# First chunk in two halves, compact state arrays in the downward scan, and a last batch on eight PSUM banks

### What is the reference?

```python
def block(x, W_m, v_vec, W_proj, out_scale, w1, b1, w2, b2):
    xn = layernorm(x)                                    # eps 1e-5
    r  = xn * rsqrt(mean(xn ** 2) + 1.1920929e-07)
    M  = (r @ W_m.T).reshape(B, T, k, 2, 2)
    M  = M / maximum(sqrt(sum(M ** 2, (-2, -1))), 1e-6)
    S  = prefix products: S[:, t] = M[:, t] @ ... @ M[:, 0]
    h  = (S @ v_vec).reshape(B, T, 2 * k)
    attn = xn + out_scale * (h @ W_proj.T)
    ffn  = gelu(xn @ w1 + b1) @ w2 + b2                  # exact gelu
    return x + attn + ffn
```

### What was edited?

- Chunk 0 is transposed, copied out of PSUM and multiplied by w1 in two pairs of sequences, each pair as soon as it is normalised. TensorE's opening run of products with the identity goes from 14 to 11, the one behind the first transposes from 3 to 4, and w1 is loaded before chunk 1 of x. ScalarE, not VectorE, normalises chunk 1.
- On the way down the tree, the states of every fourth token stand in an array `h4` of their own, those of every second token in `h2`, both without gaps; ScalarE copies `h4` into the even places of `h2` and `h2` into the even places of `h`. The products of the last level are written over the tree.
- The last batch uses all eight banks, four for each half of 256 tokens. Its projection runs half by half, and each half is moved out and stored in a turn of its own. For the banks to be free, the outputs of batches 1 and 2 come earlier in VectorE's list.
- The lists of calls of TensorE, ScalarE and VectorE are interleaved anew.

The diff, cut to its core (left out: counters of semaphores that shift by one, and the middle of VectorE's and of the other lists):

```diff
-WARM_UP, BRIDGE = 14, 3
+WARM_UP, BRIDGE = 11, 4
...
-        HP = [sb(f"HP{q}", [P, 2, 2, len(bs) * T // 2]) for q, bs in enumerate(GROUPS)]
...
+        HP = [sb(f"HP{q}", [P, 2, 2, len(bs) * T // 4]) for q, bs in enumerate(GROUPS)]
...
+        h4 = [sb(f"h4_{q}", [P, 2, len(bs) * T // 4]) for q, bs in enumerate(GROUPS)]
+        h2 = [sb(f"h2_{q}", [P, 2, len(bs) * T // 2]) for q, bs in enumerate(GROUPS)]
         h = [sb(f"h{q}", [P, 2, len(bs) * T + 1]) for q, bs in enumerate(GROUPS)]
...
-        LAST_BANKS = (psF[:, 0], psF[:, 1], psO[:, 0], psO[:, 1])
+        LAST_BANKS = ((psF, psO), (psT, psM))
...
-        DVE_XN, ACT_XN = (0, 1, 4, 5), (2, 3, 6, 7)
+        DVE_XN, ACT_XN = (0, 4, 5), (1, 2, 3, 6, 7)
...
+        def pair_bank(r):
+            return (psT if r == 0 else psM)[:, t_bank(0), 0:2 * P]
...
-                return LAST_BANKS[g][:, half * D:(half + 1) * D]
+                return LAST_BANKS[half][g // 2][:, g % 2, 0:D]
...
-            for j in range(NJ):
-                if j > 0:
-                    sp.dma_start(x_sb[:, j], x_v[j // NT, j % NT]).then_inc(x_loaded[j], 16)
-                if j == 1:
-                    sp.dma_start(w1_sb[:, :], w1).then_inc(w1_loaded, 16)
+            sp.dma_start(w1_sb[:, :], w1).then_inc(w1_loaded, 16)
+            for j in range(1, NJ):
+                sp.dma_start(x_sb[:, j], x_v[j // NT, j % NT]).then_inc(x_loaded[j], 16)
+                if j == 2:
                     sp.dma_start(wmT[:, :], W_m).then_inc(wm_loaded, 16)
...
+                    for half in range(NT):
+                        store_pair(sp, b, half, r)
+            for half in range(NT):
+                sp.wait_ge(y_ready[NB - 1], half + 1)
+                store_pair(sp, NB - 1, half, 1)
+            sp.wait_ge(out_stored, 16 * 2 * NT * NB)
...
+            def take_pair(r):
+
+                act.wait_ge(xT_done, r + 1)
+                nc.scalar.copy(xT[:, 0, 2 * r:2 * r + 2, 0:P],
+                               pair_bank(r).rearrange("p (g t) -> p g t", g=2)).then_inc(xT_ready, 1)
...
+            def copy_h4(q):
+                act.wait_ge(h4_ready, q + 1)
+                act.wait_ge(hs_ready, q + 1)
+                nc.scalar.copy(h2[q][:, :, 0::2], h4[q][:, :, :]).then_inc(h2_copied, 1)
+
+            def copy_h2(q):
+
+                act.wait_ge(h2_ready, q + 1)
+                act.wait_ge(h2_copied, q + 1)
+                for i in range(2):
+                    last = nc.scalar.copy(
+                        h[q][:, i, 0:len(GROUPS[q]) * T].rearrange("p (b t) -> p b t", t=T)[:, :, 2::2],
+                        h2[q][:, i].rearrange("p (b t) -> p b t", t=T // 2)[:, :, 1:])
+                last.then_inc(h_copied, 1)
+
+            def output_last(half):
+
+                act.wait_ge(turned, G * (3 + half + 1))
+                nc.scalar.copy(x_sb[:, NJ - NT + half, 0:2], LAST_BANKS[half][0][:, :, 0:D]).then_inc(y_act_ready, 1)
+
+            def store_last(half):
+                act.wait_ge(y_act_ready, half + 1)
+                store_pair(act, NB - 1, half, 0)
 
...
             std_dev(0)
             std_dev(1)
+            round_w1()
+            take_pair(0)
             std_dev(2)
-            take_xT(0)
-            round_w1()
+            normalise_x(1)
+            take_pair(1)
+            take_xT(1)
+            gelus(0)
+            squares(0)
             floors(0)
-            take_xT(1)
-            gelus(0, (0, 1))
-            squares(0)
-            gelus(0, (2, 3))
-            gelus(1, (0, 1))
+            gelus(1, (0,))
             normalise_x(2)
...
-            gelus(7)
+            gelus(7, (0, 1, 2))
+            copy_h4(0)
+            copy_h2(0)
+            gelus(7, (3,))
+            copy_h4(1)
+            copy_h2(1)
             output_last(0)
+            store_last(0)
             output_last(1)
-            store_last(0)
             store_last(1)
         @block.tensor
         def _(pe):
+            def transpose_pair(r):
+                for g in (2 * r, 2 * r + 1):
+                    wait_xn(pe, 0, g)
+                    mm = nc.tensor.transpose(pair_bank(r)[:, g % 2 * P:(g % 2 + 1) * P], xn[:, 0, g, :], ident[:, :])
+                mm.then_inc(xT_done, 1)
+
+            def ffn_in_pair(r, blocks=range(HC)):
+                pe.wait_ge(w1_loaded, 16)
+                pe.wait_ge(xT_ready, r + 1)
+                for c in blocks:
+                    mm = nc.tensor.matmul(f_bank(0, c)[:, 2 * r * P:(2 * r + 2) * P], w1_sb[:, c * P:(c + 1) * P],
+                                          xT[:, 0, 2 * r:2 * r + 2, 0:P], start=True, stop=True)
+                    if r == 1:
+                        mm.then_inc(f1_done, 1)
+
...
+                if j == 7 and 0 in blocks:
+                    pe.wait_ge(y_ready[1], 2)
+                    pe.wait_ge(y_ready[2], 2)
...
-                        first = j % NT == 0 and c == 0 and (g % 2 == 0 or b == NB - 1)
+                        first = c == 0 and (b == NB - 1 or j % NT == 0 and g % 2 == 0)
...
                 for j in range(NJ - NT, NJ):
                     pe.wait_ge(xn_added[j], 16)
-                for g in range(2):
-                    nc.tensor.matmul(LAST_BANKS[g][:, 0:NT * D].rearrange("p (h d) -> p h d", h=NT), ident[:, :],
-                                     x_sb[:, NJ - NT:NJ, g], start=False, stop=False, skip_group_check=True)
+                for half in range(NT):
+                    for g in range(2):
+                        nc.tensor.matmul(o_cols(NJ - NT + half, g), ident[:, :], x_sb[:, NJ - NT + half, g],
+                                         start=False, stop=False, skip_group_check=True)
...
+                pe.wait_ge(h_copied, q + 1)
                 for turn in turns:
-                    if turn > 0:
+                    if q == 0 and turn > 0:
 
                         pe.wait_ge(turned, G * turn)
-                    for half in range(NT):
+                    halves = range(NT) if q == 0 else (turn,)
...
-                                if half == NT - 1 and i == 1:
+                                if half == halves[-1] and i == 1:
                                     mm.then_inc(turned, 1)
...
             keep_clock(WARM_UP)
-            transpose_x(0)
+            transpose_pair(0)
             keep_clock(BRIDGE)
-            ffn_in(0, (0,))
+            ffn_in_pair(0)
+            transpose_pair(1)
             transpose_x(1)
-            ffn_in(0, (1,))
+            ffn_in_pair(1)
+            matrices(0)
+            ffn_in(1, (0,))
+            ffn_out(0, (0,))
             transpose_floors(0)
-            matrices(0)
-            ffn_in(0, (2, 3))
-            ffn_in(1)
-            ffn_out(0, (0,))
+            ffn_out(0, (1,))
+            ffn_in(1, (1,))
+            ffn_out(0, (2,))
             transpose_x(2)
-            ffn_out(0, (1,))
+            ffn_in(1, (2,))
             transpose_x(3)
-            ffn_out(0, (2, 3))
+            ffn_out(0, (3,))
+            ffn_in(1, (3,))
             matrices(1)
+            transpose_floors(1)
             ffn_in(2, (0, 1))
-            transpose_floors(1)
+            ffn_out(1, (0,))
+            ffn_in(2, (2, 3))
             transpose_x(4)
-            ffn_in(2, (2, 3))
...
             ffn_out(6)
-            ffn_out(7, (0, 1))
+            ffn_out(7, (0, 1, 2))
             add_residual()
-            ffn_out(7, (2, 3))
+            ffn_out(7, (3,))
             project(1, (0,))
+            project(1, (1,))
...
-            def carry(q, dst, mat, src):
+            def carry(q, dst, mat, src, ready=None):
 
                 n = mat.shape[-1]
                 done = counted("seg", seg_step, nc.vector.tensor_tensor(
                     HP[q][:, :, :, 0:n], mat.rearrange("p (i k) n -> p i k n", i=2),
-                    h[q][:, :, src].unsqueeze(1).broadcast_to([P, 2, 2, n]), ALU.mult))
+                    src.unsqueeze(1).broadcast_to([P, 2, 2, n]), ALU.mult))
                 yield
                 dve.wait_ge(seg_step, done)
-                done = counted("seg", seg_step, nc.vector.tensor_tensor(
-                    h[q][:, :, dst], HP[q][:, :, 0, 0:n], HP[q][:, :, 1, 0:n], ALU.add))
+                add = nc.vector.tensor_tensor(dst, HP[q][:, :, 0, 0:n], HP[q][:, :, 1, 0:n], ALU.add)
+                if ready is not None:
+                    add.then_inc(ready, 1)
+                    yield
+                    dve.wait_ge(ready, q + 1)
+                    return
+                done = counted("seg", seg_step, add)
                 yield
                 dve.wait_ge(seg_step, done)
 
                     dve.wait_ge(seg_step, done)
                 dve.wait_ge(hs_ready, q + 1)
 
-                block, blocks = 1 << TOP, T >> TOP
+                block, blocks, each = 1 << TOP, T >> TOP, T // 4
                 for n in range(blocks - 1):
-                    yield from carry(q, slice((n + 1) * block, total, T), level(q, TOP)[:, :, n::blocks],
```

(184 more changed lines are left out.)

63 lines of the change are left out of this document (20 added, 43 removed).

### What does the profiler show before the change?

The page is one execution under the profiler, slowest core; times in us unless marked ns, Lnnn a source line. Parts: engine busy times, 40 slices in busy tenths (PEclk is TensorE's granted clock), DMA queues, the critical chain, the costliest instruction groups (busy, mean ns, idle before and its releaser), DMA issues.

```text
span 84.5 us, 1867 instructions
## 1 busy us (share of the span) xinstructions
PE 78.0 (92%) x678; PEld 63.6 (75%) x678; DVE 73.1 (86%) x240; ACT 43.2 (51%) x77; POOL 20.5 (24%) x35
## 2 busy tenths in 40 slices
PE   2999999999999998999999999999999999999900
PEld 2996554359958885698856878999999768999800
DVE  0479999979997999999999999999999989999430
ACT  4213599799979999999976581500300003000030
POOL 3000601950595984334362400000000000000000
PEclk9999999999999999999999999999999999999998
DMA  0999941221049999999879640000000004485156
GB/s 20 304 319 286 292 103 46 43 38 43 9 79 174 178 182 184 182 190 172 152 129 176 118 87 0 4 0 0 0 8 0 0 0 123 129 228 148 35 165 173
DMA packets 12920, 9.55 MB, mean 113 GB/s; under 512 B 1136, under 2 KB 10736, under 8 KB 12912
## 3 DMA queue, kind: packets, MB, share of 16 engines
q0 software_dynamic: 2304, 4.20, 29.5%
q1 hardware_dynamic: 9792, 4.86, 22.0%
q10 hardware_dynamic: 816, 0.39, 1.6%
HBM read 3.15 MB, written 2.10 MB: 62 GB/s over the span
## 4 chain that ended last, share of the span: by engine, by line
DVE 45%; PE 38%; issue 5%; DMA 4%; ACT 1%; DVEq 1%; SPq 1%
PE psO L504 8%; DVE PR L747 8%; PE psF L476 7%; DVE TREE L752 5%; DMA x_sb<-in_L_attn_x_dram 4%; PE psM L456 4%; PE psF L504 4%; DVE HP L775 4%; PE psT L432 3%; DVE h L780 3%; DVE MT L703 3%; DVE rb L675 3%; DVE xT_lo L655 2%; DVE ra L672 2%; DVE sq L686 2%
## 5 line engine op out<-in xcount | busy, mean ns | idle before, releaser
L352 ACT ACTIVATE g_sb<-psF,b_sb 128x512 f32<-128x512 f32 x30 | 20.4, 693 | 19.1 <-PE psF L483 18.3
L504 PE MATMUL psO<-w_sb,g_sb 128*128 128x128 f32 x96 | 13.2, 275 | 0.0
L504 PEld LDWEIGHTS psO<-w_sb,g_sb 128*128 128x128 f32 x96 | 12.2, 192 | 0.7 <-issue 0.5
L479 PE MATMUL psF<-xT_hi,w_hi 128*128 128x512 f32 x24 | 10.9, 454 | 0.0
L622 DVE BATCH_NORM_STATS2 stats<-x_sb 128x6 f32<-128x128 f32 x32 | 6.9, 274 | 3.9 <-DMA x_sb<-in_L_attn_x_dram 3.9
L248 POOL DMA_DIRECT2D x_sb<-xn x8 | 7.2, 904 | 10.4 <-DMA x_sb<-b_sb 10.4
L483 PE MATMUL psF<-xT_lo,w_hi 128*128 128x512 f32 x24 | 9.5, 395 | 0.0
L480 PE MATMUL psF<-xT_hi,w_lo 128*128 128x512 f32 x24 | 9.5, 395 | 0.0
L244 POOL DMA_DIRECT2D x_sb<-b_sb x8 | 9.0, 1241 | 0.3 <-issue 0.3
L456 PE MATMUL psM<-xT,wmT 128*32 128x256 f32 x128 | 7.7, 382 | 0.4 <-DVE MT L703 0.2
L504 PEld LDWEIGHTS psT<-w_sb,g_sb 128*128 128x128 f32 x64 | 7.4, 192 | 0.2
(11 more groups left out here) (90 smaller groups left out, 142.1 us busy)
## 6 DMA issues: line engine op xcount, KB each, us to landing
x_sb<-b_sb POOLq DMA_DIRECT2D x8, 256.0 KB, 5.2
x_sb<-xn POOLq DMA_DIRECT2D x8, 256.0 KB, 4.7
x_sb<-in_L_attn_x_dram SPq DMA_DIRECT2D x7, 256.0 KB, 4.6
out_dram<-x_sb SPq DMA_DIRECT2D x14, 128.0 KB, 2.0
w_sb<-in_L_ffn_w_dram SPq DMA_DIRECT2D x2, 256.0 KB, 4.7
b_sb<-in_L_ffn_b_dram SPq DMA_DIRECT2D x1, 256.0 KB, 8.5
out_dram<-x_sb ACTq DMA_DIRECT2D x2, 128.0 KB, 2.5
x_sb<-in_L_attn_x_dram SPq DMA_DIRECT2D x1, 128.0 KB, 2.5
```

Source lines behind the costliest of these rows:

```text
L352: nc.scalar.activation(g_sb[:, c, j], f_bank(j, c), ACT.Gelu, bias=b1_sb[:, c:c + 1]).then_inc(gelu_ready, 1)
L479: nc.tensor.matmul(bank, w1_hi[:, cols], xT_hi[:, slot(j)], start=True, stop=False)
L504: nc.tensor.matmul(o_cols(j, g), g_sb[:, c, j, g * P:(g + 1) * P], w2_sb[:, c], start=first, stop=False, skip_group_check=True)
```

### How long did it take before?

| | us |
|---|---|
| median of 3 executions | 85.87 |
| lowest, highest | 85.81, 86.31 |
| profiled execution: its own time | 86.33 |
| profiled execution: span of the trace | 84.5 |
| TensorE busy (PE) | 78.0 (92% of the span) |
| VectorE busy (DVE) | 73.1 (86%) |
| ScalarE busy (ACT) | 43.2 (51%) |
| GpSimd busy (POOL) | 20.5 (24%) |
| chain of work that ended last | DVE 45%, PE 38%, issue 5%, DMA 4% |

### Faster or slower?

The edit saved 0.7% of the run time.

The changed kernel takes 85.59 us (median of 18 executions, 85.19 to 85.74) against 86.10 us before (18 executions, 85.61 to 86.69). The ratio is 0.993, with a 95% interval of 0.9907 to 0.9953: 0.7% faster, 0.5 us, where 1.7 us were forecast. Timed a second time it took 85.54 us against 85.84 us (0.994, 0.9909 to 0.997).

The account below looks back on a forecast made before the run. TensorE and VectorE were taken to bound the kernel almost together; start 1.0, pause 0.3 and end 0.4 us sum to 1.7 us off 85.87, so 84.2 us, range 82.9 to 86.3.

Parts of the forecast that it names:

- The start: 1.0 us was to be gained: Chunk 0's opening on TensorE: first products near 7.1 instead of 8.65 us, part lost again to a pause; 1.0 us gained.
- a pause that follows: TensorE pauses near 9 us: chunk 0's other two sequences are normalised behind the statistics of chunks 1 and 2.
- TensorE's later work is the same: TensorE after the start: its work does not change, so the 1.0 us gained there stays in the sum.
- three products fewer: TensorE's opening run: 0.2 to 0.4 us saved per product, so chunk 0's first transposes begin near 6.0 us.
- strongest way to lose: ScalarE squares batch 0 late, delaying every later batch's matrices by 2.5 us: 87.0 us; slower by over 1%: 0.12.
- The 0.31 us pause goes; the rest becomes slack.: TensorE's wait before the first projection: VectorE's savings remove 0.31 us; what else VectorE saves shortens nothing.
- The sizes of the wide levels: VectorE's long scan without strides: 768 outputs from 1.56 to about 0.9 us, 384 sums from 0.87 to about 0.5.
- The end: 0.4 us was to be gained: After 80.44 us: two outputs on each engine (0.76 us) become one, the first half leaving under the second's projection; 0.4 us.

### Why was the prediction right in its direction and three times too large?

**The main cause.** The forecast was 1.7 us less, 84.2 us; measured were 0.5 us less, 85.59 us. Two of the three parts make the kernel faster, and they alone account for the gain: the kernel before with only the compact arrays and the new last batch took 85.36 us (ratio 0.9955) and, on another chip, 85.43 us (0.9961), beside 85.54 us (0.994) for the whole change there. The third part, the new start with its order of calls, adds nothing to the median. Alone it made the kernel 0.9 us slower (86.79 us, ratio 1.0102). In the whole change its cost is hidden for the most part, because the compact arrays gave VectorE 1.35 us to spare and the late start uses up about half of that. That is where the forecast gain went.

**The start: 1.0 us was to be gained.** The prediction let the first products with w1 start 1.5 us earlier, near 7.1 and not at 8.65 us, took off about 0.5 us for a pause that follows, and carried the remaining 1.0 us through to the end, since "TensorE's later work is the same". The first step was right; carrying it through failed, and that is most of the error.

- The earlier first product came. To see it, traces with the same clock must be compared. In every trace the record of TensorE's granted clock begins, with the full 2.4 GHz, at some point between 4.43 and 7.52 us; ahead of it the records of the opening run (two for each product) are 0.213 us apart, behind it 0.112, and from this spacing it is inferred that the clock was at its lower level (1.2 GHz) until then. Where that point is early, the first product started at 6.80 us with the new start (clock from 4.93 us) and at 7.93 to 8.65 us in six traces with the old one (from 4.43 to 5.25 us). Where it is late, it started at 8.03 us in two traces with the new start (from 7.49 and 7.52 us) and at 8.80 us with the old one (from 7.21 us). So three products fewer, six records, save 0.7 us at the upper level and 1.3 us ahead of it, what was forecast or more (0.2 to 0.4 us each); this is an estimate from the spacing. The two traces of before and after hide it: 14 products took 5.16 us and 11 took 5.06, since the second run had the wide spacing throughout. The Trainium skill ("TensorE: Matmul & The Clock Gate", "What's actually happening") says that how many products run at the lower level at a kernel's start differs from run to run. The traces agree: between 13 and 26 of the 28 records of the same opening run start before the recorded clock.
- In the trace of before it was not the length of this run alone that counted. The last of the first four transposes began at 7.56 us, behind VectorE's normalising, which ended at 7.50; the run had ended at 6.67. In the new start only two are wanted, and these sequences are normalised first.

```profile
6.72 1.16 PE L432 MATMUL psT<-ident,xn 128*128 128x128 f32 x4
...
6.93 0.57 DVE L647 TENSOR_SCALAR xn<-x_sb,rstd,nmr 128x128 f32<-128x128 f32 x2
```

- An earlier first product is not an earlier kernel. In one execution of the changed kernel the first products started 1.23 us earlier than in another (6.80 against 8.03 us), and the first projection came 0.14 us earlier. What follows hangs on the second half of chunk 0 and on chunk 1: chunk 1's statistics began at 6.34 us (5.02 before, with w1 loaded behind it), and its normalising ran on ScalarE from 8.30 to 9.95 us.
- The sum followed TensorE alone. Batch 0's squares, on ScalarE, moved from 13.28 to 15.03 us, and VectorE idled 1.46 us for them. That this alone is costly was shown by moving nothing else: with one more GELU ahead of the squares the kernel before took 86.86 us against 85.97 us, 0.9 us more. The delay has two sources. TensorE comes to the 32 products of batch 0's matrices 1.38 us later, behind the second pair's products, so the squares could not have begun before 14.51 us (12.58 + 1.93); ScalarE's four GELUs ahead of them add at most 0.5 us.

```profile
11.20 1.93 PE L456 MATMUL psM<-xT,wmT 128*32 128x256 f32 x32
...
12.58 1.93 PE L501 MATMUL psM<-xT,wmT 128*32 128x256 f32 x32
```

The prediction named late squares, behind the GELUs, as its strongest way to lose: matrices of every later batch 2.5 us later, 87.0 us in all for the whole change. The new start alone took 86.79 us. The kind of delay was right, and the total came out near by another sum: with the new start alone TensorE began the matrices of batch 3 at 43.42 us and before at 43.08, and the states came at 66.98 and before at 66.35 us, far less than 2.5 us later. With the compact arrays to cover for it, no loss was left in the median, but no gain either. That median may hide two cases of opposite sign. Sorted by the mean granted clock, the executions of one chip show the whole change about 0.3 us ahead of the kernel without the start where the clock's mean is 0.989 to 0.993, and about 0.2 us behind it in the others. This was read after the fact and not tested.

**"The 0.31 us pause goes; the rest becomes slack."** Right. With VectorE's states earlier, only the 0.31 us pause ahead of the first projection was to be won. The compact arrays alone gained 0.2 us (85.69 us, ratio 0.9975) and left VectorE 1.35 us of slack. The sizes of the wide levels were right too: 0.95 and 0.56 us measured, about 0.9 and 0.5 forecast. The Trainium skill ("SBUF — State Buffer", "Door 1: The DMA port swizzle", the note on 16-byte lines) says that each access that crosses to a new 16-byte line pays. The trace agrees: with states read from every fourth float (16 bytes) 768 outputs took 1.56 us, with the states read without gaps 0.95 us, while 1536 outputs took 1.76 us both with the states read from every second float (8 bytes), before, and without gaps, now.

**"TensorE's later work is the same."** The work was, its stream was not. Between the first product and the first projection it took 58.30 us in the changed kernel, and 57.64 us with the compact arrays and the new last batch but the old order; in the other trace of the changed kernel, with the first product at 6.80 us, it took 59.39. Part of that is VectorE's delay handed on: TensorE starts batch 3's matrices at 43.40 us, and VectorE frees their banks at 43.19 (42.53 and 42.38 us with the old order). One suspected part, blocks of the first product that stand in a row and wait for two banks, measured nothing when it was put into the better kernel alone (85.34 us on one chip, 85.36 us without it on another; 0.9948 and 0.9955 of the kernel before). How the remaining few tenths divide stays open.

**The end: 0.4 us was to be gained, since one output on each engine is left at the end and not two.** Right. From the first projection to the end of the span it took 18.0 us in all four traces with the old last batch and 17.6 to 17.7 us in all six with the new one. In the times it is less plain: on top of the compact arrays the new last batch brought 85.69 down to 85.36 us, with intervals that overlap (0.9954 to 0.9997, and 0.9924 to 0.9987), and by itself it took 85.91 against 85.90 us (ratio 0.9987, 0.9959 to 1.0015). The form was not quite as forecast: ScalarE's second output waits 0.53 us, for the most part behind the issue of its first store (from 80.28 to 80.74 us).

**The sum.** Ahead of the first projection 1.3 us were forecast (1.0 and 0.3) and the traces of before and after show 0.17; behind it 0.4 were forecast and they show 0.43. The 0.17 us are one execution against another, and the clock reached its upper level at 5.25 us in the first and at 7.49 us in the second.

### What carries over to other kernels?

When a start is split so that one engine begins earlier, follow every engine to the first result that the other engines wait for, here batch 0's squares; the first product's time says nothing. Where two engines reach a meeting point together, a part that makes one of them faster shows no gain, but it can hide the loss of another part: time the parts separately before keeping them all. An opening run on TensorE has a length that varies between executions of one kernel, so one trace does not give its price: compare traces in which the spacing of its products changes at the same time. And when the executions of one kernel fall in two groups, compare group with group before a change is called worth nothing.

### What did the runs show of the hardware that was not expected?

- The same opening of 14 products with the identity took 4.77, 4.86, 4.90, 4.92, 5.14, 5.16 and 6.09 us in seven traces, and the one of 11 took 4.34, 5.06 and 5.06 us in three. The order follows the time at which the record of the granted clock begins: 4.43, 4.63, 4.70, 4.75, 5.21, 5.25 and 7.21 us; 4.93, 7.49 and 7.52 us. Ahead of it the records of the run are 0.213 us apart, behind it 0.112, while the page and the windows print 1.00 on both sides.
- A read in steps of 16 bytes costs VectorE about 1.6 times as much as one without gaps (1.56 against 0.95 us for 768 outputs), a read in steps of 8 bytes nothing (1.76 us for 1536 outputs in both).
